# Node stages of a four-layer graph network: root, reciprocal and normalization one group later, and one operation for a group's four places

**Profile.** The page is one execution under the profiler, slowest core; times in us unless marked ns, Lnnn a source line. Parts: engine busy times, 40 slices in busy tenths (PEclk is TensorE's granted clock), DMA queues, the critical chain, the costliest instruction groups (busy, mean ns, idle before and its releaser), DMA issues. The chain is left out here.

```text
span 4256.3 us, 112427 instructions
## 1 busy us (share of the span) xinstructions
PE 3472.5 (82%) x18787; PEld 2540.1 (60%) x18959; DVE 3089.2 (73%) x13490; ACT 2141.7 (50%) x6374; POOL 1931.4 (45%) x2461
## 2 busy tenths in 40 slices
PE   1399997777699999999888667775666999998887
PEld 1388887666655555555555455554555777776444
DVE  6798997777789999999888323227995444445777
ACT  0133334555667777777666322224554444443666
POOL 0277774222144444444333577773333555554332
PEclk9999999999999999999999766665556999999999
DMA  5155555555422222222499433336774444444776
GB/s 181 38 112 109 111 110 141 164 165 165 148 57 57 57 57 57 57 57 57 121 287 285 125 102 102 100 99 199 231 230 151 139 141 143 139 141 144 227 229 204
DMA packets 492585, 578.83 MB, mean 136 GB/s; under 512 B 83616, under 2 KB 340774, under 8 KB 492184
## 3 DMA queue, kind: packets, MB, share of 16 engines
q0 software_dynamic: 94080, 233.17, 21.3%
q1 hardware_dynamic: 341982, 242.10, 19.3%
q10 hardware_dynamic: 56448, 102.79, 6.5%
HBM read 370.46 MB, written 222.91 MB: 139 GB/s over the span
## 5 line engine op out<-in xcount | busy, mean ns | idle before, releaser
L1214 POOL DMA_INDIRECT group_gathered<-rows,group_idx x784 | 741.5, 946 | 448.6 <-ACT group_idx L1264 215.1
L996 PE MATMUL edge_p_z<-w,edge_xT 128*128 128x512 f32 x1568 | 748.8, 598 | 0.0
L1094 DVE SCALAR_TENSOR_TENSOR edge_pick<-edge_p_z,is_rel,edge_pick 128x128 f32<-128x128 f32 x2352 | 645.6, 342 | 25.8 <-issue 14.7
L811 POOL DMA_INDIRECT edge_gathered<-rows,edge_idx x392 | 372.4, 950 | 492.2 <-PE edge_p_T L974 473.8
L1671 PE MATMUL node_p_y<-node_sumrows,node_place 128*128 128x128 f32 x2352 | 431.4, 337 | 198.1 <-DVE node_place L1711 140.1
L1671 PEld LDWEIGHTS node_p_y<-node_sumrows,node_place 128*128 128x128 f32 x2352 | 379.9, 238 | 356.0 <-issue 226.7
L1019 PEld LDWEIGHTS edge_p_sum<-edge_msg,edge_one_hot 128*128 128x128 f32 x3136 | 444.2, 191 | 190.6 <-issue 98.6
L811 POOL DMA_INDIRECT edge_gathered<-in_x_aug,edge_idx x392 | 371.8, 949 | 299.9 <-ACT edge_idx L795 194.4
L1019 PE MATMUL edge_p_sum<-edge_msg,edge_one_hot 128*128 128x132 f32 (+1 forms) x3136 | 481.2, 276 | 2.5 <-DVE edge_acc L1121 2.5
L1292 ACT COPY group_totals<-group_p_acc 128x512 f32<-128x512 f32 x196 | 114.9, 586 | 605.8 <-PE group_p_acc L1375 408.7
L1601 ACT ACTIVATE node_out<-node_y,node_shift,node_rstd 128x128 f32<-128x128 f32 x784 | 321.6, 480 | 121.4 <-DVE node_shift L1779 120.8
(11 more groups left out here) (235 smaller groups left out, 7537.1 us busy)
## 6 DMA issues: line engine op xcount, KB each, us to landing
rows<-node_out ACTq DMA_DIRECT2D x294, 256.0 KB, 2.3
node_x<-rows POOLq DMA_DIRECT2D x294, 256.0 KB, 3.6
tight<-group_out SPq DMA_DIRECT2D x196, 256.0 KB, 2.2
node_sumrows<-tight SPq DMA_DIRECT2D x588, 64.0 KB, 2.7
sums<-edge_out SPq DMA_DIRECT2D x392, 66.0 KB
node_x<-in_x_aug POOLq DMA_DIRECT2D x98, 264.0 KB, 3.9
sums<-edge_out SPq DMA_DIRECT2D x392, 64.0 KB
group_weight<-by_dst_weight SPq DMA_DIRECT2D x98, 256.0 KB, 3.6
```

Source lines behind the costliest of these rows:

```text
L811: pool.indirect_dma_start(gathered[:, t.slot, :], None, rows_in, bass.IndirectOffsetOnAxis(ap=idx[:, t.slot:t.slot + 1], axis=0))\
L996: ins = pe.matmul(p_z[t.b][:, rels, :], x, c.w1[:, rels, :], start=True, stop=True)
L1094: dve.scalar_tensor_tensor(pick[:, r % 2, j, :], p_z[j][:, r, :], c.is_rel[:, bass.ds(t.n, 1), r], pick[:, r % 2, j, :], ALU.mult, ALU.add ...
L1214: pool.indirect_dma_start(gathered[:, g.b, k, :], None, rows_in, bass.IndirectOffsetOnAxis(ap=idx[:, g.b, k:k + 1], axis=0))\
```

**Timings so far.**

| what | value |
|---|---|
| median of 3 runs | 4247.22 us (4245.67 to 4253.81) |
| profiled execution, its own time | 4257.85 us |
| its span in the trace | 4256.3 us |
| busy: PE / DVE / ACT / POOL | 82% / 73% / 50% / 45% of the span |
| place matrices, line 1711, four layers | 1568 operations, 335.8 us of DVE |
| normalization, line 1601, four layers | 1568 operations, 613.4 us of ACT |
| statistics, line 1755, four layers | 1568 operations, 344.9 us of DVE |

**Task.**

```python
def _layernorm(x, axis=-1, eps=1e-05):
    m = jnp.mean(x, axis=axis, keepdims=True)
    v = jnp.var(x, axis=axis, keepdims=True)
    return (x - m) / jnp.sqrt(v + eps)
...
    x = _layernorm(x + _L0_gnn_ref(x, edge_attr_7, node_vec1, edge_weight1, src, dst, ...), axis=-1)
    x = _layernorm(x + _L1_gnn_ref(x, edge_index, edge_type_8, L1_gnn_weight, L1_gnn_bias), axis=-1)
    x = _layernorm(x + _L2_gnn_ref(x, node_vec1, node_vec1_n2, src, dst), axis=-1)
    x = _layernorm(x + _L3_gnn_ref(x, edge_index, edge_attr_64, edge_weight, ...), axis=-1)
```

**Patch.** ACT: `root` runs three (layer 0) or two groups behind instead of two or one, `norm` and `store` four or three behind instead of three or two; in layer 0 `relu_own` and `root` now stand ahead of `norm`. In layer 3 ACT no longer makes half of bias times degree. DVE: the reciprocal comes first in a step, three or four groups behind; the four places of a group are one `tensor_tensor` over 512 columns with both operands broadcast, and so is bias times degree, all of it on DVE; `moments` is split from the statistics, with `shift` between them.

```diff
@@ -1571,21 +1571,13 @@
                     wait(act, made, g.n - 1)
                     act.activation(own[:, g.b, :, :], p_h[:, :, :], ACT.Relu).then_inc(owned, 1)
 
-                def bias_times_degree(g):
-                    if not g.real:
-                        return
-                    wait(act, summed, g.n - 1)
+                def root(g):
+
+                    if not g.real:
+                        return
+                    act.wait_ge(measured, g.n + 1)
+                    wait(act, inverted, g.n + 1 - NODE_RING)
                     act.sem_inc(passed_act, 1)
-                    for k in (0, 1):
-                        ins = act.activation(own[:, g.b, k, :], c.bn2_all[:, :], ACT.Copy,
-                                             scale=c.deg[:, bass.ds(g.n * QUAD + k, 1)])
-                    ins.then_inc(owned, 1)
-
-                def root(g):
-
-                    if not g.real:
-                        return
-                    act.wait_ge(measured, g.n + 1)
                     act.activation(std[:, g.slot, :, None], moments[:, g.slot, :, 1:2], ACT.Sqrt, bias=c.eps[:, 0:1])\
                         .then_inc(rooted, 1)
 
@@ -1613,17 +1605,15 @@
                 def step(g):
                     if layer == 0:
                         copy_turned(g)
+                        relu_own(g.back(1))
+                        root(g.back(3))
+                        norm(g.back(4))
+                        store(g.back(4))
+                    else:
+                        root(g.back(2))
                         norm(g.back(3))
                         store(g.back(3))
-                        relu_own(g.back(1))
-                        root(g.back(2))
-                    else:
-                        if layer == 3:
-                            bias_times_degree(g)
-                        root(g.back(1))
-                        norm(g.back(2))
-                        store(g.back(2))
-                walk_groups(act, step, 3 if layer == 0 else 2, unroll=NODE_RING)
+                walk_groups(act, step, 4 if layer == 0 else 3, unroll=NODE_RING)
                 for h in range(NODE_RING):
                     act.wait_ge(stored[h], stored.base[h] + 16 * stored.uses[h])
 
@@ -1677,7 +1667,6 @@
                         ins = pe.matmul(p_y[s][:, :, :], c.ident[:, :], x[:, s, :, :], start=False, stop=True)
                     if layer == 3:
                         pe.wait_ge(owned, g.n + 1)
-                        pe.wait_ge(owned_late, g.n + 1)
                         pe.matmul(p_y[s][:, :, :], c.twice[:, :], x[:, s, :, :], start=False, stop=False)
                         ins = pe.matmul(p_y[s][:, :, :], c.ident[:, :], own[:, g.b, :, :], start=False, stop=True)
                     ins.then_inc(summed, 1)
@@ -1707,19 +1696,18 @@
                     wait(dve, summed, g.n - 1)
                     if layer == 0:
                         dve.wait_ge(marked, g.n + 1)
-                    for k in range(QUAD):
-                        ins = dve.tensor_scalar(place[:, g.b, k, :], c.ramp[:, 0:P],
-                                                c.node_of[:, bass.ds(g.n * QUAD + k, 1)], None, ALU.is_equal)
-                    ins.then_inc(placed, 1)
+                    dve.tensor_tensor(place[:, g.b, :, :], c.ramp[:, None, 0:P].to_broadcast([P, QUAD, P]),
+                                      c.node_of[:, g.tiles()][:, :, None].to_broadcast([P, QUAD, P]),
+                                      ALU.is_equal).then_inc(placed, 1)
 
                 def bias_times_degree(g):
                     if not g.real:
                         return
                     wait(dve, summed, g.n - 1)
-                    for k in (2, 3):
-                        ins = dve.tensor_scalar(own[:, g.b, k, :], c.bn2_all[:, :],
-                                                c.deg[:, bass.ds(g.n * QUAD + k, 1)], None, ALU.mult)
-                    ins.then_inc(owned_late, 1)
+                    dve.sem_inc(passed_dve, 1)
+                    dve.tensor_tensor(own[:, g.b, :, :], c.bn2_all[:, None, :].to_broadcast([P, QUAD, D]),
+                                      c.deg[:, g.tiles()][:, :, None].to_broadcast([P, QUAD, D]),
+                                      ALU.mult).then_inc(owned, 1)
 
                 def make(g):
                     if not g.real:
@@ -1754,21 +1742,24 @@
                         src = y[:, s, k, :] if layer in (0, 2) else p_y[s][:, k, :]
                         ins = dve.bn_stats(stats[:, s, k, :], src)
                     ins.then_inc(halves, 1)
+
+                def moments_of(g):
+                    if not g.real:
+                        return
                     dve.wait_ge(halves, g.n + 1)
+                    wait(dve, rooted, g.n + 1 - NODE_RING)
                     dve.sem_inc(passed_dve, 1)
                     for k in range(QUAD):
-                        ins = dve.bn_aggr(moments[:, s, k, :], stats[:, s, k, :])
+                        ins = dve.bn_aggr(moments[:, g.slot, k, :], stats[:, g.slot, k, :])
                     ins.then_inc(measured, 1)
 
                 def invert(g):
 
                     if not g.real:
                         return
-                    s = g.slot
                     dve.wait_ge(rooted, g.n + 1)
-
                     wait(dve, normed, g.n + 1 - NODE_RING)
-                    dve.reciprocal(rstd[:, s, :], std[:, s, :]).then_inc(inverted, 1)
+                    dve.reciprocal(rstd[:, g.slot, :], std[:, g.slot, :]).then_inc(inverted, 1)
 
                 def shift_of(g):
 
@@ -1781,15 +1772,16 @@
 
                 def step(g):
                     late = 1 if layer == 0 else 0
+                    invert(g.back(3 + late))
                     mark(g)
                     if layer == 3:
                         bias_times_degree(g)
-                    invert(g.back(2 + late))
                     if layer in (0, 2):
                         make(g.back(1 + late))
-                    shift_of(g.back(2 + late))
                     measure(g.back(1 + late))
-                walk_groups(dve, step, 3 if layer == 0 else 2, unroll=NODE_RING)
+                    shift_of(g.back(3 + late))
+                    moments_of(g.back(1 + late))
+                walk_groups(dve, step, 4 if layer == 0 else 3, unroll=NODE_RING)
```

More of the change, by code:

```diff
@@ L1514, in node_stage @@
             y = sb("y", [P, NODE_RING, QUAD, D])
-        (placed, turned, copied, product, owned, summed, made, halves, measured, rooted, inverted, shifted, normed,
-         marked, owned_late, passed, passed_act, passed_pool, passed_dve) = sems(
+        (placed, turned, copied, product, owned, summed, made, halves, measured, inverted, shifted, normed,
+         marked, rooted, passed, passed_act, passed_pool, passed_dve) = sems(
             nc, ctx, L, "placed", "turned", "copied", "product", "owned", "summed", "made", "halves", "measured",
-            "rooted", "inverted", "shifted", "normed", "marked", "owned_late", "passed", "passed_act", "passed_pool", "passed_dve")
+            "inverted", "shifted", "normed", "marked", "rooted", "passed", "passed_act", "passed_pool", "passed_dve")
         x_in, sums_in, stored = c.x_in, c.sums_in, c.rows_out
@@ L1572, in relu_own @@
                     act.activation(own[:, g.b, :, :], p_h[:, :, :], ACT.Relu).then_inc(owned, 1)
-                def bias_times_degree(g):
-                    if not g.real:
-                        return
-                    wait(act, summed, g.n - 1)
-                    act.sem_inc(passed_act, 1)
-                    for k in (0, 1):
-                        ins = act.activation(own[:, g.b, k, :], c.bn2_all[:, :], ACT.Copy,
-                                             scale=c.deg[:, bass.ds(g.n * QUAD + k, 1)])
-                    ins.then_inc(owned, 1)
                 def root(g):
@@ L1588, in root @@
                     act.wait_ge(measured, g.n + 1)
+                    wait(act, inverted, g.n + 1 - NODE_RING)
+                    act.sem_inc(passed_act, 1)
                     act.activation(std[:, g.slot, :, None], moments[:, g.slot, :, 1:2], ACT.Sqrt, bias=c.eps[:, 0:1])\
```

**Estimate beforehand.** DVE was taken to bound the third stage, DMA the second, waits the first and fourth; 80 + 4 + 27 + 31 - 12 = 130 us off 4247; forecast 4118 us, 8 times in 10 between 4070 and 4180.

**Effect.** Change in run time: -3.9%.

The kernel after takes 4086.10 us (median of 4 runs, 4084.55 to 4086.69) against 4249.69 us for the kernel before on the same chip: ratio 0.9614, 95% interval 0.9598 to 0.9631, 163.6 us less.

What follows compares the result with a forecast made beforehand.

Steps and rivals of the forecast that it cites:

- ring of waits: First node stage: root, reciprocal, shift and normalization follow within one turn, so ACT waits 120.8 us and DVE 66.0 us.
- First stage: First node stage: one group further behind, it falls to DVE's own need, 3.95 us a group from 4.80, about 80 us.
- The places: Node stages, DVE: one comparison of 512 columns, about 0.74 us, replaces four overlapped of 278 ns; perhaps 0.1 us a group.
- Third stage: Third node stage, DVE-bound: shorter places and shift moved between statistics and aggregation give about 0.28 us a group, 27 us.
- Fourth stage: Fourth node stage: PE waits on ACT and DVE; bias leaves ACT, 3.47 to about 3.15 us a group, 31 us.
- Second stage: Second node stage: DMA engines are at 0.94, so only about 4 us gained.
- Drain: End of every node stage: draining one group later costs about 3 us each, 12 us back.
- The way to a slower end: Comparison and product with both operands broadcast run at half rate, some 1.4 us each: about 4290 us; chance slower 0.03.

**Why the prediction was right in its direction and range, and where it missed.**

The main cause of the measured outcome, 163.6 us less, is the first node stage, which lost 101.1 us of its 476.7 because the extra group of lag and the new order took apart a ring of waits between DVE and ACT. Before, DVE waited 66.0 us there for the square root and ACT 120.8 us for the shift; after, 0.5 and 9.5. With later groups and new order alone that stage took 391.0 us; with the merged operations alone 473.1; with merged operations and new order but without the extra group 431.5. So, one upon the other, the merged operations took 3.6 us off that stage (476.7 to 473.1), the new order 41.6 (to 431.5) and the extra group 55.9 (to 375.6); beside the lag and order, the merged operations are worth 15.4 (391.0 to 375.6). The extra group with the old order was not run. Over the whole kernel the extra group decides: without it the time was 4251.27 us, hardly under the 4257.90 of the kernel before beside it, since the new order without the lag made the third stage 385.7 us, where the merged operations alone had left it at 329.9. The second cause is the fourth stage, 55.7 us less, and there it is mostly bias times degree leaving ACT: with the merged operations and ACT's half moved, but the old lag and order, that stage had already lost 51.5 us.

- First stage, forecast: a ring of waits sets the pace, and without it the stage falls to what DVE itself needs, put at 3.95 us a group, 80 us off. The mechanism held, the size was low. It came to 3.72 us a group (361.1 us between the first and the last of 98 places, by 97), from 4.75. The term took DVE's need from its busy time before, 3.70 us a group, and added 0.25 of idle time. After, DVE is busy 322 of 360 us, 3.33 a group, and idle 0.39: its need was sized too high. Nor does DVE alone set the end: PE, 96% busy, has become the fullest engine.

- The places, forecast: one operation for four gains some 0.1 us a group, not three quarters. Right in kind. One operation of 512 columns took 0.685 us where 0.74 was scaled, and four of 278 ns had run overlapped, 0.84 us from the first start to the last end. Merged operations alone took 12.7 us off the third stage, 0.13 us a group. The Trainium skill, page "VectorE: DVE Perf Modes", section on the TRN2 errata (a fixed extra latency per instruction for SBUF sources), gives an fp32 tensor-tensor add (N + 151) / 0.96 ns, 691 ns for 512 columns; the trace's 685 ns for this comparison agrees within 1%.

- Third stage, forecast: the shift moved into the gap between statistics and aggregation, and shorter places, give 0.28 us a group, 27 us. This step failed. The stage lost 7.5 us, 0.10 us a group (3.43 to 3.33). The shift had not been costing DVE anything: it stood in the other gap, in which the statistics wait for the last `y`. Putting it back alone left the stage at 334.4 us against 335.1, and from the first `y` to the aggregation 2.21 us pass either way. What remained was the shorter place: from an aggregation to the next `y` DVE took 1.10 us on the mean where it had taken 1.25. Part of that was lost again, as from the first `y` to the aggregation it had been 2.15 us before, and 1.7 us went into the longer drain. The lag and order by themselves make this stage 8.3 us slower (350.9 us with them alone, 342.6 before), a cost that the forecast put at the drain alone; why `y` to aggregation takes longer stays open.

- Fourth stage, forecast: PE waits on ACT's and DVE's turns, and with the bias off ACT a group goes from 3.47 to 3.15 us, 31 us. The direction held, the term was sized by half. It measured 55.7 us, 2.91 us a group. What had been missed is that ACT's turn, all that it does in order for one group with the waits on its own results, was full although ACT was busy only two thirds of the stage (226 of 340 us): with the bias split between ACT and DVE again, the rest as after, the stage took 320.6 us, ACT needed 3.11 us from one bias to the next, and PE's product started 0.10 us after each bias. With the bias on DVE as four operations it took 302.4, so most of the gain is ACT's share gone. DVE had the room the prediction gave it: it is busy 246 of 270 us. The lag was not needed for it: the merged operations and ACT's share moved, with the old lag and order, brought 51.5 of the 55.7 us. Later groups and new order alone brought 28.6, but on top of the others only the last 4.2. The merged places did nothing here (320.6 us with them, 320.0 without, both with the bias split).

- Second stage, forecast: held at the DMA engines, 4 us. It was 4.9 us, no more than the 5 us by which this stage differs between traces of three kernels that are the same in it (272.9 to 277.9); the DMA engines' share is 0.94 before and 0.96 after.

- Drain, the groups still under way after the last place, forecast: a group later in every stage, 12 us back. From the last place to the last store it was 16.0, 8.0, 10.0 and 9.9 us before and 14.5, 10.7, 11.7 and 11.0 after, together 4.0 us.

- The way to a slower end, broadcast operands at half rate (1.4 us): did not happen, 0.685 us. The 4290 us put on it came without a working: with the gains of the last three stages gone and the rest kept, 80 less 12 us would still be won.

That the sum came as near as it did (130 us forecast, 163.6 measured) is in part luck: the first and fourth stage gave 24 and 28 us more than their terms less the drain, and the third gave 17 less, so the step that failed does not show in the total.

**What to carry to other kernels.**

When two engines hand a small result to and fro within one turn of a loop, look for the way there and back in the wait table of both; one more group of lag removes it, but a reordering without that lag can lose as much as it wins (here, together with the merged operations, 431.5 us in the first stage and 385.7 in the third, 45 better and 43 worse than before). An engine with a low busy share may still have a full turn: add up its instructions in order, with the waits on its own results and its DMA issues, from one group's start to the next. And before booking a gain for work moved into a gap, check that it was not hidden in another gap already.

**What the runs showed of the hardware that was not expected.**

On DVE four operations of 128 columns, 278 ns each, run from the first start to the last end in 0.84 us, not in 1.11, while one of 512 columns takes 0.68: the merging is worth 0.13 us a group on a full DVE (329.9 us against 342.6 in the third stage, by 98 groups), and next to nothing where DVE waits anyway (473.1 us against 476.7 in the first stage). That the four overlap had been reckoned with. What had not is that DVE has two places in a group where a short operation costs nothing: between `y` and the statistics, and between the statistics and the aggregation that reads them, where it stands idle for 0.15 to 0.19 us with nothing in between. The shift, 0.14 us, could stand in either without a change in the stage (334.4 and 335.1 us).
